# Second attention: the low product of the 64-channel rest as pairs of 64-row tiles

## What was changed

The high by low product of the rest leaves the five products of a key or value piece. For each pair of neighbouring pieces, `rests` does it first, for both, as two 64-row products: rows 0 to 63 of the array on `st`, rows 64 to 127 on a new copy `below` of the rest's high part, which GpSimd writes. They open the accumulation in both turning banks, at even heads, directly behind the scores. The pieces are ordered anew so that no query piece splits a pair, the weights are split in the order in which the pieces need them, and VectorE's low part of the context moves from the end of a batch to its head 8. The low by low product of the rest is no longer computed.

```diff
+    c.below = [sbuf(g, where, f"{name}_ctx_below{u}", [P, NK], F16) for u in range(2)] if below else None
...
@@ context_hi
+    if c.below:
+
+        g.nc.gpsimd.tensor_copy(c.below[u][:, :], raw[:, 1, :]).then_inc(c.below_done, 2)
@@ attention1
-                     [(raw_q[:, :, :], [t[:, :, :] for t in wq]), (raw_0[:, :], [t[:, :] for t in wkv0]),
-                      (raw_1[:, :], [t[:, :] for t in wkv1]), (raw_o[:, :, :], [t[:, :, :] for t in wo])])
+                     [(raw_0[:, :], [t[:, :] for t in wkv0]), (raw_1[:, :], [t[:, :] for t in wkv1]),
+                      (raw_q[:, :, :], [t[:, :, :] for t in wq]), (raw_o[:, :, :], [t[:, :, :] for t in wo])])
...
-        pieces = [("q", 0), ("k", 0), ("k", 1), ("q", 1)] + [("k", i) for i in range(2, HPAIRS)] + \
+        pieces = [("k", i) for i in range(4)] + [("q", 0), ("q", 1)] + [("k", i) for i in range(4, HPAIRS)] + \
                  [("v", i) for i in range(2 * KT)]
...
+                def rests(b, u, i):
+
+                    if i == 0:
+
+                        pe.wait_ge(c.hi_done, 2 * b + 2)
+                        pe.wait_ge(c.below_done, 2 * b + 2)
+                        pe.wait_ge(c.lo_done, 2 * b + 2)
+                    for r in range(2):
+                        bank_read(b - 1, i + r)
+                    for r in range(2):
+                        rows = slice(r * C_REST, (r + 1) * C_REST)
+                        (kind, j), at = pieces[i + r], bank(1 - u, i + r)
+                        x, wt = (c.st, c.below)[r][u], wkv1[1]
+                        if kind == "k":
+                            nc.tensor.matmul(psum[:, at, 0:NK], wt[rows, j * P:(j + 1) * P], x[rows, :],
+                                             start=True, stop=False)
+                        else:
+                            t, first = j // 2, INNER + j % 2 * BANK
+                            nc.tensor.matmul(psum[0:KW, at, :], x[rows, t * KW:(t + 1) * KW],
+                                             wt[rows, first:first + BANK], start=True, stop=False)
+
                 def piece(b, u, i):
...
-                    if i == 1:
-
-                        pe.wait_ge(c.hi_done, 2 * b + 2)
-                        pe.wait_ge(c.lo_done, 2 * b + 2)
-                    bank_read(b - 1, i)
+                    if i % 2 == 0 and kind != "q":
+                        rests(b, u, i)
                     if kind == "q":
+                        bank_read(b - 1, i)
...
-                        terms = context_terms(c, u, wkv0, wkv1)
+                        terms = context_terms(c, u, wkv0, wkv1)[:-1]
                         for n, (x, wt) in enumerate(terms):
-                            flags = dict(start=n == 0, stop=n == len(terms) - 1)
+                            flags = dict(start=False, stop=n == len(terms) - 1)
...
+                        if h == CONTEXT_AT and more and not (isinstance(b, int) and b == BATCH - 2):
+                            context_lo(g, dve, c, b + 2, u)
                     if not more:
                         o_lo(b, 1)
                         residual(b, u)
-                    elif not (isinstance(b, int) and b == BATCH - 2):
-                        context_lo(g, dve, c, b + 2, u)
```

More of the change, by code:

```diff
@@ L330, in products, with context_buffers @@
     return ((x[0], w[0]), (x[0], w[1]), (x[1], w[0]))
-def context_buffers(g, where, name, raws=2):
+def context_buffers(g, where, name, raws=2, below=False):
     c = Named()
@@ L342, in context_buffers @@
     c.st = [sbuf(g, where, f"{name}_ctx_st{u}", [P, NK], F16) for u in range(2)]
+    c.below = [sbuf(g, where, f"{name}_ctx_below{u}", [P, NK], F16) for u in range(2)] if below else None
+    c.below_done = g.sem(f"{name}_ctx_below_done")
     c.loaded = [g.sem(f"{name}_ctx_loaded{u}") for u in range(raws)]
@@ L350, in context_load @@
     wait(sp, c.hi_done, 2 * (b - 1))
+    if c.below:
+        wait(sp, c.below_done, 2 * (b - 1))
     wait(sp, c.lo_done, 2 * (b - 1))
@@ L1644, in attention1 @@
         s = {n: g.sem("a1_" + n) for n in names}
-        c = context_buffers(g, here, "a1")
+        c = context_buffers(g, here, "a1", below=True)
         kT = [pair(g, here, f"a1_kT{u}", [P, HPAIRS, NK]) for u in range(2)]
@@ L1672, in scores_need @@
             return max(pieces.index(("q", j // 4)), pieces.index(("k", j)))
-        Y_AT, EXPS_AHEAD = 4, 3
+        Y_AT, EXPS_AHEAD, CONTEXT_AT = 4, 3, 8
         turns = [t for i in range(PIECES) for t in (["y"] if i == Y_AT else []) + [i]]
@@ L1852, in before @@
                     for i in range(PIECES):
-                        if i < 2:
-                            pe.wait_ge(s_split, (1, 3)[i])
+                        if i == 0:
+                            pe.wait_ge(s_split, 2)
+                        if i == 4:
+                            pe.wait_ge(s_split, 3)
                         piece(0, 0, i)
```

## The computation

```python
q = query @ w_q                       # 256 -> 1024
kv = context @ w_kv                   # 192 -> 2048
k, v = jnp.split(kv, 2, axis=-1)
scores = jnp.einsum('bhqd,bhkd->bhqk', q, k) * SCALE
attn = jax.nn.softmax(scores, axis=-1)
out = jnp.einsum('bhqk,bhkd->bhqd', attn, v)
return out @ w_out + b_out
```

## The kernel as it stood

| what | number |
|---|---|
| median of three runs | 1503.13 us (1501.86 to 1507.01) |
| profiled execution, its own time | 1501.63 us |
| its span in the trace | 1499.9 us |
| TensorE matmuls busy | 1245.6 us, 83% |
| VectorE busy | 986.1 us, 66% |
| ScalarE busy | 799.1 us, 53% |
| GpSimd busy | 247.8 us, 17% |
| reading out a key piece's high part on ScalarE (line 1889), mean of one | 486 ns |

### Its profile

How to read it: one execution, slowest core, us unless ns; L and a number is a source line. 1 busy time by engine, 2 the same in 40 slices (tenths; PEclk the granted TensorE clock), 3 DMA queues, 4 the chain that set the end, 5 groups by cost and what they waited for, 6 DMA issues and landing times. The chain is left out here.

```text
span 1499.9 us, 35579 instructions
## 1 busy us (share of the span) xinstructions
PE 1245.6 (83%) x12272; PEld 927.9 (62%) x12273; DVE 986.1 (66%) x2202; ACT 799.1 (53%) x2034; POOL 247.8 (17%) x263
## 2 busy tenths in 40 slices
PE   3978679926696999995269999999999999986786
PEld 2645445525686888884146777777777777763465
DVE  5844373376884555554677776777777777766998
ACT  2566246624694444441146555555555555555985
POOL 1145224440530111111010000000000000000133
PEclk9989889965898999997589999999999999997887
DMA  6011201107675555664500000000000000001000
GB/s 178 1 41 43 94 24 29 42 23 211 203 236 188 208 211 213 222 222 143 142 21 12 12 12 11 10 10 10 10 10 11 10 10 0 1 1 60 1 26 25
DMA packets 52310, 110.19 MB, mean 73 GB/s; under 512 B 5786, under 2 KB 28068, under 8 KB 51732
## 3 DMA queue, kind: packets, MB, share of 16 engines
q1 hardware_dynamic: 49012, 100.84, 21.1%
q0 software_dynamic: 3216, 8.28, 1.5%
HBM read 50.78 MB, written 14.71 MB: 44 GB/s over the span
## 5 line engine op out<-in xcount | busy, mean ns | idle before, releaser
L1904 ACT ACTIVATE a_pT<-psum 125x336 f32<-125x336 f32 x256 | 115.2, 450 | 144.9 <-PE psum L1819 144.7
L1953 DVE TENSOR_REDUCE a_max<-psum 112x2 f32<-112x750 f32 x128 | 119.8, 936 | 65.3 <-PE psum L1808 65.3
L1896 ACT ACTIVATE a_p<-psum,a_max 112x375 f32<-112x375 f32 x256 | 146.5, 573 | 8.0 <-DVE a_max L1953 6.9
L1497 ACT ACTIVATE m_xn<-psum,m_b 128x128 f32<-128x128 f32 x280 | 80.1, 369 | 129.1 <-PE psum L1420 124.8
L1819 PE MATMUL psum<-ident,a_p 112*125 112x112 f32 x768 | 137.0, 287 | 6.1 <-DVE a_p L1963 4.6
L1819 PEld LDWEIGHTS psum<-ident,a_p 112*125 112x125 f32 x768 | 110.1, 188 | 36.1 <-DVE a_p L1963 7.6
L1963 DVE TENSOR_SCALAR a_p<-a_p,a_recips 112x375 f32<-112x375 f32 x256 | 112.2, 440 | 5.0
L1833 PE MATMUL psum<-a_pT,a_v 125*64 125x112 f32 x1536 | 101.7, 267 | 0.0
L1889 ACT ACTIVATE a_kT_hi<-psum 128x375 f16<-128x375 f32 x128 | 62.2, 486 | 73.5 <-PE psum L1791 73.5
L804 ACT ACTIVATE a0h_p<-psum 125x896 f32<-125x896 f32 x96 | 86.2, 923 | 28.4 <-PE psum L894 27.9
L1735 POOL TENSOR_TENSOR a_base<-xs,a_bo 112x256 f32<-112x256 f32 x16 | 13.6, 853 | 529.6 <-DVE xs L1980 529.6
(11 more groups left out here) (301 smaller groups left out, 3784.0 us busy)
## 6 DMA issues: line engine op xcount, KB each, us to landing
m_raw<-m_w_in SPq DMA_DIRECT2D x72, 256.0 KB, 3.5
xT_hi<-m_w_hi SPq DMA_DIRECT2D x18, 512.0 KB
xT_lo<-m_w_lo SPq DMA_DIRECT2D x18, 512.0 KB
m_raw<-m_w_hi SPq DMA_DIRECT2D x17, 512.0 KB, 2.9
m_raw<-m_w_lo SPq DMA_DIRECT2D x17, 512.0 KB, 3.8
a0h_vb<-a_v SPq DMA_DIRECT2D x16, 421.9 KB
a0kv_ctx<-ctx_in SPq DMA_DIRECT2D x16, 375.0 KB, 7.4
a_ctx<-ctx_in SPq DMA_DIRECT2D x16, 375.0 KB, 3.0
```

The costliest lines, as they stand in the source:

```text
L1497: last = nc.scalar.activation(br[half][:, f * P:(f + 1) * P], psum[:, 2 * u + half, f * P:(f + 1) * P], ACT.Relu, bias=m.b1[:, e, half * H ...
L1896: nc.scalar.activation(pf[h % P_BUFS][:, :], psum[0:NQ, h % 4, 0:NK], ACT.Exp, bias=neg_max[h // 2 % 4][:, h % 2:h % 2 + 1], accum_out=sum ...
L1904: nc.scalar.activation(pT[h % T_BUFS][:, :], ps_pt, ACT.Copy).then_inc(s["p_out"], 1)
L1953: v.tensor_reduce(neg_max[h // 2 % 4][:, :], psum[0:NQ, first:first + 2, 0:NK], AX.X, ALU.max, negate=True).then_inc(s["max"], 1)
```

## On the chip

New time over old: 1.0154, so slower.

| what | before | after |
|---|---|---|
| median | 1503.59 us (1501.86 to 1507.01) | 1526.91 us (1524.65 to 1530.7) |
| ratio, 95% interval | | 1.0154 [1.0132, 1.0176] |
| span of the profiled execution | 1499.9 us | 1525.2 us |
| first product of batch 0's keys to first scores | 759.58 to 779.24: 19.66 us | 760.08 to 788.89: 28.81 us |
| first to last maximum of scores (the loop) | 780.0 to 1341.5: 561.5 us | 789.6 to 1367.5: 577.9 us |

The kernel is 1.5% slower. Of the 25.3 us by which the span grew, 9.2 lie ahead of the loop and 16.4 in it; the rest of the program differs by 0.3 us.

A forecast was written before the change was run, and what follows sets the result against it. TensorE was taken to bound the second attention's loop, busy 37.00 of 37.00 us; 1503 - 19 (pairs) + 7 (stalls) + 4 (start) gave about 1495 us. The prediction was 1494 us, range 1484 to 1503.

The forecast's parts named there:

- TensorE bounds the loop, and the pairs save 1.29 us a batch: Second attention's loop: TensorE sets the time; seven pairs replace 14 full products, saving 1.29 us per batch, 19.3 us over 15.
- The stall: Loop, pairs behind key or query pieces: waiting for the odd piece's readout costs 0.12 us on average each, about 7 us.
- The start: Ahead of the loop, no scores fill the gap: about 0.6 us for each of seven pairs, 4 us.
- The sum: Whole kernel: 1503 less 19 saved, plus 7 for loop stalls and 4 ahead of the loop, about 1495 us.
- both taken as off the path: GpSimd's third copy and VectorE's moved context work: claimed to lie off the path, with no time added for them.
- The way named to a slower kernel: Loop: pairs wait over 1 us for both banks behind VectorE's lagging queue, six a batch; near 1510 us; slower 0.07.

## Afterwards

### Why the prediction was wrong

The main cause of the slower time: a pair, the two 64-row products that open two neighbouring pieces, needs both PSUM banks, so also that of the odd piece (the second of the two pieces before). At two of the seven pairs of a batch TensorE waits 1.12 and 0.91 us for the bank of an odd key piece, because that piece's readout stands behind the readout of the attention's output in the queues of ScalarE and VectorE. That is 2.03 us against the 1.29 us which the pairs save. With the output's readout moved one head later, behind the key piece's, and nothing else changed, the batch fell from 37.24 to 35.41 us and the kernel from 1526.91 to 1501.57 us.

- **TensorE bounds the loop, and the pairs save 1.29 us a batch: right.** An undelayed pair starts 0.16 us behind the scores, both halves at once, and the piece 0.26 us behind it, where it came 0.25 us behind the scores before. The time of a batch closes with that saving: 36.23 - 1.29 + 2.27 us of waits is 37.21, measured 37.24.
- **The stall, estimated at 0.12 us at each of the four pairs behind a key or query piece and 7 us in all: the step that failed.** The reason was the right one, that a pair needs the odd piece's bank a head earlier. But the line of work ahead of that readout was counted as transposed weights and exponentials only. At heads 1 and 9 the output's readout is in it as well, 0.54 us on ScalarE, which first waits for TensorE's product with the values, and 0.62 us on VectorE. Of the four pairs, those of heads 6 and 8 do not wait at all, those of heads 2 and 10 2.03 us together; with 0.24 us at the transposes and the piece behind, 15 batches lose 34 us, not 7.
- **The Trainium skill, page "PSUM — Partial Sum Buffer", section "Engine vs sequencer instructions", says that the queues of ScalarE, VectorE and GpSimd are strict FIFO.** The trace agrees: ScalarE stood idle for 0.31 us in front of the output's high part, at 1129.43 us, though the key piece's last product was drawn as ended at 1128.66; the key piece's high part came only behind it, at 1129.87, where with the output's readout moved it came 0.66 us behind the start of that last product and not 1.53.
- **The start, 4 us for the two banks that no longer overlap ahead of the loop: right in kind, too small.** TensorE's gaps grew from 2.4 to 8.1 us, by 5.7, and the stretch from the first product of keys to the first scores by 9.2, from 19.66 to 28.81 us. The sum had no term for the other 3.5 us: a query piece that the new order moved into this stretch, and the clock, which stayed at half until after 770 us where it had risen by 765. With the context's low part put back at the end of a batch, which leaves the start as it is, the clock rose by 765 us and the stretch took 25.69 us, so this part differs between executions. With batch 0 built without pairs it took 20.28 us.
- **GpSimd's third copy (into the new tile `below`) and VectorE's low part of the context, moved to head 8, both taken as off the path: nearly.** The context work delays head 10's transposes by 0.20 us; put back at the end of the batch it cost more, 37.41 us a batch.
- **The way named to a slower kernel** had waits of over 1 us at the pairs, and such waits came, at two pairs and not six. It laid them to the context work in VectorE's queue; with that work put back the waits stayed. Its price did not follow from it either: six waits of over 1 us, less the 1.29 us saved, are over 4.7 us a batch and 70 us in 15 batches, where the time named, 1510 us, is 7 us over the kernel before.

The sum as it came out: 19.3 us saved, 34 lost to waits in the loop and 9.2 at the start, 24 us net, beside a span that grew by 25.3 us. The miss lies in the size of two terms, the loop's waits above all: 27 of some 32 us, and there because one item of the queues was left out.

### What to carry to other kernels

A product that opens two turning buffers at once halves the distance at which they turn: before making it, list everything that stands ahead of the last reader of the second buffer, in every engine's queue, and at each step of the loop by itself, since an item that comes twice a batch is lost in a mean. Where such an item can go behind that reader, move it first: here that alone was worth 25 us of 1527. What is paid for by other work in a loop has to be priced apart for the first pass and the last, where that other work is missing: ahead of the loop TensorE's gaps grew by 5.7 us with the pairs, and in the last batch the later readout made two waits of 1.09 us.

### What the hardware showed that was not expected

In the last batch the granted clock fell to half in some executions and not in others, and a wait of TensorE of about 1 us does not decide it. With the output's readout moved in every batch, TensorE waited 1.09 us at head 3 of the last batch (up to 1324.41 us), and the clock stayed at 1.00; it waited 1.09 us again at head 11, and the clock, 0.95 from 1330 to 1340 us, was 0.53 in the next 10 us. Twelve products with the values, drawn as 0.80 us ahead of the second wait, are drawn as 1.39 us behind it. Timeline of TensorE with the output's readout moved, last batch:

```profile
1335.12 0.80 PE L1859 MATMUL psum<-a_pT,a_v 125*64 125x112 f32 x12
...
1339.04 1.39 PE L1859 MATMUL psum<-a_pT,a_v 125*64 125x112 f32 x12 [1.09 <-DVE a_oT_lo L1996]
```

With batch 0 built without pairs and the output's readout where it was, the longest wait of TensorE behind the last maximum was 0.63 us, and yet the clock fell near 1363 us; the stretch from 1360 to 1370 us:

```profile
1360.00:1370.00 10.00, 7.89 (x69) 6.73 (x69) 1.53 (x4) 2.46 (x7) 0.00 (x0) 0.83 0.00 0
```

In the changed kernel itself the corresponding stretches, 1360 to 1370 us and 1370 to 1380 us, kept a clock of 1.00, with TensorE busy 8.03 and 6.50 us of each, and in its loop the waits of 0.91 and 1.12 us in every batch left the clock at 1.00 (880 to 1340 us). So in these traces the late readout goes with an earlier fall of the clock, one execution of each kernel; that it causes the fall is not shown.
